# Five-group rings, rounds written out as constants, and table stores issued by two queues in a graph network kernel

## The chip, the cores and the metric

The kernel runs on one NeuronCore of one Trainium2 chip. The time is device microseconds of one execution. Before the change it is 12018.62 us, the median of three runs (12002.51 to 12023.15 us).

## The reference

Four graph layers follow one another on 50,000 nodes of 128 fp32 features and 25,000 edges sorted by destination; after each, the input is added and the rows are layer-normalized. The change lies in the second one, whose core is this (cut):

```python
def prop(z):
    return segment_sum(edge_weight[:, None] * z[src], dst, num_segments=N)
for i in range(5):                       # five inner layers
    z = h @ W[i] + b[i]
    x_start = prop(z)
    xi = h
    for _ in range(5):                   # five propagation rounds
        xi = (prop(xi) + x_start) / 2.9
    out = gamma[i] * (xi - mean(xi)) / sqrt(var(xi) + 1e-5) + beta[i]
    h = where(out > 0, out, 0.01 * out)
return h[seg_ids]                        # seg_ids are all zero here
```

A round of propagation takes the row of each edge's source, weighs it, and adds the rows of edges with the same destination.

## The kernel before

**Tiling.** The 25,000 edges are cut into T = 200 tiles of 125 edges. Four tiles (GR = 4) are a group, so a round has 50 groups, numbered 0 to 49 here; "odd" and "even" are of this number. The first inner layer is computed with scalars only; the loop over l in `over_layers` then does four layers. Each has a turn (`turn_act`, `turn_dve`, `turn_pe`: normalize, leaky step, first state) and five rounds k = 0 to 4. That makes 20 rounds and 4000 gathers. The state of every edge position lies in a table in DRAM (`tabs`): a round reads one table and writes the other.

**One group in a round.** GpSimd issues one indirect DMA for each tile (`l1_gather`, L965), which brings 128 rows of 512 bytes into a slot of the ring `G` of RG = 16 tiles, so four groups. TensorE takes a short matmul for each tile (L1386, two instructions each), whose result is that tile's contribution to the running sum of a segment that began in an earlier tile; each adds one to the semaphore `l_row`. VectorE waits for them and makes the running sums (`running_sums`: a copy, L396, and four steps one after another, L398). TensorE then multiplies each tile by its mask (L1401), and the last of these matmuls adds one to `l_sum`. VectorE waits for `l_sum` and evicts the group from PSUM into the ring `Y` of four groups (L1346; in round k = 4 a copy, L1339, and a square). SyncE stores the group to the other table (`l1_store`, L951, 256 KB). VectorE makes the masks of the next group (L419) right after an eviction.

**What else a round does.** In round k = 0 ScalarE copies groups for a further matmul of each group (L1378, `l_z`), and VectorE adds the bias to it (L1331). In round k = 4 nothing is stored; TensorE transposes (L1397) and forms sums over nodes (L1361, L1363), and ScalarE evicts the transposes (L1355).

**What orders the gathers.** A round's first gather waits until all stores of the round before have landed (`l_tab`). Gathers 0 to 15 then go out back to back. From tile 16 on GpSimd waits once for every eight tiles: tile t waits until (t - 16)/4 + 2 groups are through TensorE and the running sums, so tile 16 waits for groups 0 and 1, tile 24 for 2 and 3, and so on; every one of these waits ends with an odd group.

**Loops.** SyncE, VectorE, ScalarE and TensorE run a round as a hardware loop of 12 passes with four groups in each, and the two groups left over written out behind it (`group_loop`), all of it inside the hardware loop over l. Tile addresses and the values of waits are made in registers. GpSimd's 200 gathers of a round are written out, inside the loop over l.

Of the kernel before, what the change touches and what calls it, by code (L numbers as in the profile page):

```python
# [7 lines left out]
P, D = 128, 128  # L8
# [6 lines left out]
TG = T // 2  # L15
RG = 16
NG = RG // GR
LI = T // RG
LREM = (T - LI * RG) // GR
TP = T + U  # L20
# [15 lines left out]
def build(nc, x0, src, dst, ea, ew, w0, b0, w1, b1, gamma, beta, w2, b2, we, be, coef, linw, linb, asrc, adst, out):  # L36
    assert CHUNKS % SLOTS == 0 and T * TE == E and IT * U == T and LI * RG + LREM * GR == T and NG % 2 == 0 and LREM % 2 == 0 and CHUNKS * NJ == NC_ and CHUNKS % 2 == 0
    ctx = ExitStack()
# [29 lines left out]
    with ctx:  # L68
# [72 lines left out]

        cf = sb("cf", [4, 2, GR * P])
        rows4 = sb("rows4", [4, 2 * D])
# [776 lines left out]

        def slot_uses(q):

            return LI + (1 if q < LREM else 0)
# [19 lines left out]
        def rows_of(tab, tile):  # L943

            return tab.rearrange("(p t) f -> p t f", t=T)[:, bass.ds(tile, GR), :]

        def l1_store(sp, l, k):
            n0 = rounds(l, k + 1)
            for i, q in group_loop(sp):
                sp.wait_ge(l_ev, 2 * n0 + NG * i + q + 2)  # L950
                sp.dma_start(rows_of(tab_out(k), RG * i + GR * q), group_of(Y, q)).then_inc(l_tab[q], 16)  # L951

        def l1_gather(pool, l, k):
            g0 = 2 * rounds(l, k)
            stored = [16 * slot_uses(q) * round_no(l, k + 1) for q in range(NG)]
            steady(pool, *stored)
            for q in range(NG):
                pool.wait_ge(l_tab[q], stored[q])
# [12 lines left out]
        def half(i, q):  # L971

            return NG // 2 * i + q // 2

# [3 lines left out]
        def two_ahead(eng, one, two):  # L978

            for q in range(2):  # L980
                one(0, q)
            for i, q in group_loop(eng):
                if not (isinstance(i, int) and i == LI):
                    one(i + (q + 2) // NG, (q + 2) % NG)
                two(i, q)
# [22 lines left out]
        WV = flatY[:, 2 * T:4 * T].rearrange("p (k t) -> p k t", k=2)  # L1008
        rowbuf = cf[0:1].rearrange("p h f -> p (h f)")
        tile_keep = rowbuf[:, 0:T]  # L1010
# [175 lines left out]
        def scalars_pe(pe):  # L1186
# [58 lines left out]
            for g in range(T // GR):  # L1245
                q = g % NG
                pe.wait_ge(o_cf[q], 16 * (g // NG) + 16)
                if g >= NG:
                    pe.wait_ge(l_xc, g - NG + 1)
                nc.tensor.matmul(bank(q), rows4[0:3, 0:D], Y[0:3, GR * q:GR * q + GR, :].rearrange("p s f -> p (s f)"),  # L1250
                                 start=True, stop=True).then_inc(o_ex, 1)

        def scalars_act(act):
            for g in range(T // GR):
                act.wait_ge(o_ex, g + 1)
                nc.scalar.copy(zt_of(g // NG, g % NG), PS[:, g % NG, :, :]).then_inc(l_xc, 1)

        def turn_act(act, l):
# [3 lines left out]
            def scaled(i, q):  # L1262
                h, f = q % 2, IT * (l - 1) + half(i, q)
                steady(act, f)
                act.wait_ge(l_h[h], f)
                nc.scalar.activation(UR[h][:], zt_of(i, q), ACT.Identity, scale=scol[:, 0:1],
                                     bias=tcol[:, 0:1]).then_inc(l_u[h], 1)

            def kept(i, q):
                h, f = q % 2, IT * (l - 1) + half(i, q)  # L1270
                steady(act, f + 1, f, IT * (l - 1))
# [6 lines left out]
        def turn_dve(dve, l):  # L1278
            def leaky(i, q):
                h = q % 2  # L1280
                dve.wait_ge(l_u[h], IT * (l - 1) + half(i, q) + 1)
# [3 lines left out]
            def first_state(i, q):  # L1285
                h = q % 2
                dve.wait_ge(l_hz[h], IT * (l - 1) + half(i, q) + 1)
                dve.wait_ge(l_tab[q], 16 * (slot_uses(q) * round_no(l, 0) + i))
                nc.vector.tensor_tensor(group_of(Y, q), PS[:, HZB[h], :, :], wide(bias, P, GR),
                                        ALU.add).then_inc(l_ev, 1)  # L1290
            two_ahead(dve, leaky, first_state)

        def turn_pe(pe, l):
            for i, q in group_loop(pe):
                h = q % 2
                pe.wait_ge(l_hc[h], 2 * IT * (l - 1) + half(i, q) + 1)
# [5 lines left out]
        def inner_act(act, l):  # L1302
            for i, q in group_loop(act):
                h, n = q % 2, IT * (l - 1) + NG // 2 * i + q // 2
                steady(act, IT * l, n)
                act.wait_ge(l_hz[h], IT * l)
                act.wait_ge(l_z[h], n)
                nc.scalar.copy(HTR[h][:], zt[:, bass.ds((RG * i + GR * q) * D, GR * D)]
                               .rearrange("p (s f) -> p s f", f=D)).then_inc(l_hc[h], 1)

        def got_before(l, k, slot):

            return (LI + (1 if slot < GR * LREM else 0)) * (NL * (l - 1) + k)

# [4 lines left out]
        def l1_dve(dve, l, k):  # L1319
            g0 = 2 * rounds(l, k)  # L1320
            last = k == NL - 1
            for i, q in group_loop(dve):
                h, g, tile = q % 2, g0 + NG * i + q, RG * i + GR * q
                dve.wait_ge(l_sum, g)
# [3 lines left out]
                if inner(l, k):  # L1328
                    n = IT * (l - 1) + NG // 2 * i + q // 2
                    dve.wait_ge(l_z[h], n + 1)  # L1330
# [11 lines left out]
                else:  # L1342
                    if inner(l, k):
                        dve.wait_ge(l_za[h], n + 1)
                    dve.wait_ge(l_tab[q], 16 * (slot_uses(q) * round_no(l, k + 1) + i))
                    nc.vector.tensor_tensor(group_of(Y, q), PS[:, SUM + h, :, :],  # L1346
# [3 lines left out]
        def last_act(act, l):  # L1350
            with act.Fori(0, IT) as i:
                for h in range(2):
# [13 lines left out]
        def l1_pe(pe, l, k):  # L1366
            g0 = 2 * rounds(l, k)
            last = k == NL - 1
            for i, q in group_loop(pe):
                h, g, tile = q % 2, g0 + NG * i + q, RG * i + GR * q  # L1370
                gl = 2 * IT * l + NG * i + q

                if inner(l, k):
                    n = NG // 2 * i + q // 2
                    pe.wait_ge(l_hc[h], 2 * IT * (l - 1) + IT + n + 1)
# [66 lines left out]
        def over_layers(eng, program):  # L1442

            program(0)
            with eng.Fori(1, NL) as l:
                program(l)

        s_gb, l_rb, l_fin = sem("s_gb"), sem("l_rb"), sem("l_fin")
        with nc.Block() as block:
            @block.sync  # L1450
            def _(sp):
# [4 lines left out]
                def layer(l):  # L1456
                    if isinstance(l, int):
# [4 lines left out]
                    if not isinstance(l, int):  # L1462
# [3 lines left out]
                    if isinstance(l, int):  # L1466
                        scalars_sp(sp)
# [4 lines left out]
                for q in range(NG):  # L1472
                    sp.wait_ge(l_tab[q], 16 * slot_uses(q) * (NL - 1) * NL)

            @block.gpsimd
            def _(pool):
                def layer(l):
                    if isinstance(l, int):
                        scalars_pool(pool)
# [8 lines left out]
            def _(dve):  # L1488
# [8 lines left out]
                def layer(l):  # L1497
                    if isinstance(l, int):

# [35 lines left out]
            def _(act):  # L1535
                def layer(l):
                    if isinstance(l, int):
                        scalars_act(act)
                        return
                    else:  # L1540
                        steady(act, NCOEF * l)
                        act.wait_ge(l_col, NCOEF * l)
                        turn_act(act, l)
                        inner_act(act, l)
                    last_act(act, l)
                over_layers(act, layer)

            @block.tensor
            def _(pe):
                def layer(l):  # L1550
                    if isinstance(l, int):
                        pe.wait_ge(l_wr, 1)
# [822 lines left out]
```

## Time and profile before

| | |
|---|---|
| median of three runs | 12018.62 us |
| the profiled execution: its time | 11995.85 us |
| its span, first to last instruction | 11994.1 us |
| mean granted TensorE clock | 0.687 |
| the five-layer part's four turns and 20 rounds | about 1991 to 9346 us |
| TensorE, VectorE, GpSimd busy | 57%, 52%, 54% of the span |

Busy shares are averages over stages with different limits. A timeline row gives the start in us, the duration in us, the engine, the line, the operation with what it writes and reads, its count, and in brackets how long the engine was idle before it and what ended that. A round lasts from its first gather to the next round's first gather.

### The profile page before, as it was taken

Reading aid. Unit: us, or ns where it says so; the run is one execution under the profiler, and the core shown is the slowest. Engines: PE = TensorE matmul, PEld = TensorE weight load, DVE = VectorE, ACT = ScalarE, POOL = GpSimd, SP = SyncE. Lnnn points to the kernel's source line nnn. Section 1 sums busy time; section 2 is a strip of 40 time slices with the busy share of each in tenths; the row PEclk is TensorE's granted clock in tenths of the full one; section 3 lists DMA queues with packets and bytes.
Section 4 is the critical chain, followed back from the end, with each engine's and each line's share of the span. In section 5 each row is a group of like instructions: output and inputs, shape, how many; then the busy total and the mean of one; then the engine's idle time right before and its main releaser. Section 6 shows DMA issues by size and latency. Waiting matters only on the chain. (4 is left out here: it accounts for less than half of the span.)

```text
span 11994.1 us, 149789 instructions
## 1 busy us (share of the span) xinstructions
PE 6782.4 (57%) x33931; PEld 5074.2 (42%) x33931; DVE 6277.9 (52%) x20811; ACT 1432.6 (12%) x3027; POOL 6513.3 (54%) x6508
## 2 busy tenths in 40 slices
PE   3544547665567656567656667655567266570072
PEld 2333214443356444356443446544346144560051
DVE  5576545555545555545555554555554755550067
ACT  0022003000002000001100000200000500351005
POOL 4667351555643556553455654356554555676646
PEclk8755767766677766667776667776667577785555
DMA  3143001344422344421334431334431511692106
GB/s 121 38 159 122 2 2 54 70 82 83 84 47 65 69 79 84 82 56 40 87 76 83 84 63 30 92 73 84 83 72 31 181 48 52 146 200 37 24 20 267
DMA packets 526027, 950.80 MB, mean 79 GB/s; under 512 B 187011, under 2 KB 269788, under 8 KB 525604
## 3 DMA queue, kind: packets, MB, share of 16 engines
q0 software_dynamic: 192000, 330.22, 18.4%
q1 hardware_dynamic: 316196, 516.19, 13.8%
q10 hardware_dynamic: 17664, 102.61, 2.1%
q8 instruction: 51, 0.84, 0.0%
q14 instruction: 116, 0.95, 0.0%
HBM read 502.28 MB, written 458.64 MB: 80 GB/s over the span
## 5 line engine op out<-in xcount | busy, mean ns | idle before, releaser
L965 POOL DMA_INDIRECT G<-tab,gidx x4000 | 3805.8, 951 | 3554.8 <-issue 1897.5
L1401 PE MATMUL PS<-G,M 128*128 128x128 f32 x8000 | 2131.7, 408 | 1945.6 <-DVE G L396 1626.8
L1401 PEld LDWEIGHTS PS<-G,M 128*128 128x128 f32 x8000 | 1722.9, 276 | 2402.2 <-DVE G L396 1827.1
L1386 PE MATMUL PS<-G,lring 128*1 128x128 f32 x8000 | 1498.3, 348 | 224.9 <-DMA G<-tab,gidx 184.4
L398 DVE SCALAR_TENSOR_TENSOR G<-G,whole,PS 1x128 f32<-1x128 f32 (+1 forms) x3300 | 1103.5, 334 | 823.7 <-issue 128.2
L1346 DVE TENSOR_TENSOR Y<-PS,big 128x512 f32<-128x512 f32 x800 | 553.4, 692 | 1334.0 <-remote 1079.2
L419 DVE TENSOR_SCALAR M<-keyrow,keycol,wccol 128x128 f32 (+1 forms) x4004 | 1135.3, 364 | 29.3 <-issue 8.2
L1386 PEld LDWEIGHTS PS<-G,lring 128*1 128x1 f32 x8000 | 719.6, 100 | 779.7 <-DMA G<-tab,gidx 226.7
L1355 ACT COPY big<-PS 128x512 f32 x200 | 117.0, 585 | 5453.5 <-remote 3647.8
L1397 PE MATMUL PS<-M,G 128*128 128x128 f32 x1600 | 486.3, 401 | 437.9 <-DVE G L396 431.6
L1066 POOL DMA_INDIRECT Y<-pair_d,G x400 | 402.3, 1006 | 359.7 <-DMA pair_d<-UT 207.4
L1397 PEld LDWEIGHTS PS<-M,G 128*128 128x128 f32 x1600 | 376.3, 289 | 503.6 <-DVE G L396 472.1
L1211 PE MATMUL PS<-big 128*128 128x400 f32 x800 | 388.3, 622 | 354.8 <-issue 254.5
L747 ACT ACTIVATE big<-big,nb,rs 128x128 f32<-128x128 f32 x1173 | 461.3, 480 | 482.5 <-POOL nb L738 414.2
L1339 DVE COPY Y<-PS 128x512 f32<-128x512 f32 x200 | 138.3, 692 | 642.0 <-remote 430.0
L398 DVE SCALAR_TENSOR_TENSOR carry<-G,whole,PS 1x128 f32<-1x128 f32 (+1 forms) x1100 | 367.6, 334 | 139.8 <-issue 0.5
L1211 PEld LDWEIGHTS PS<-big 128*128 128x128 f32 x800 | 165.7, 228 | 576.1 <-issue 530.5
L396 DVE COPY G<-carry 1x128 f32<-1x128 f32 (+1 forms) x1100 | 269.4, 245 | 265.3 <-PE PS L1386 155.3
L1331 DVE TENSOR_TENSOR big<-PS,bias 128x512 f32 (+1 forms) x200 | 138.0, 690 | 375.9 <-remote 367.8
L2217 PE MATMUL PS<-ident,AL 128*100 128x128 f32 x8 | 2.0, 426 | 580.6 <-DVE AL L2163 580.6
L1649 POOL DMA_INDIRECT agg<-Y,sidx x200 | 199.3, 996 | 238.0 <-DVE Y L1731 189.1
L1768 PE MATMUL PS<-big,lring 128*1 128x128 f32 x800 | 174.3, 406 | 250.9 <-DVE big L1692 247.3
(498 smaller groups left out, 11639.0 us busy)
## 6 DMA issues: line engine op xcount, KB each, us to landing
tab<-Y SPq DMA_DIRECT2D x1000, 256.0 KB
big<-agg SPq DMA_DIRECT2D x90, 832.0 KB, 12.7
G<-tab,gidx POOLq DMA_INDIRECT x4000
big<-x SPq DMA_DIRECT2D x60, 832.0 KB, 8.8
xt_d<-big SPq DMA_DIRECT2D x30, 858.0 KB, 13.6
x2n<-big ACTq DMA_DIRECT2D x30, 838.5 KB
big<-x2n SPq DMA_DIRECT2D x30, 838.5 KB
agg<-big ACTq DMA_DIRECT2D x30, 832.0 KB
```

The source lines that it names most:

```text
L396: nc.vector.tensor_copy(row0(j), carried).then_inc(made, 1)
L398: nc.vector.scalar_tensor_tensor(carried if jj == GR else row0(j), row0(j - 1), whole[0:1, bass.ds(tile + jj - 1, 1)], local(jj - 1), ALU. ...
L419: return nc.vector.tensor_scalar(M[:, slot, :], keyrow[:, bass.ds(t * P, P)], keycol[:, bass.ds(t, 1)], weights[:, bass.ds(t, 1)], ALU.is_ ...
L747: ins = nc.scalar.activation(X[0:np_, j, 0:D], V[0:np_, j, :], ACT.Identity, scale=rs[0:np_, s, j:j + 1], bias=nb[0:np_, s, j:j + 1])
L965: pool.indirect_dma_start(G[:, t % RG, 0:D], None, tab_in(k), bass.IndirectOffsetOnAxis(ap=gidx[:, t:t + 1], axis=0)).then_inc(l_got[t % R ...
L1066: pool.indirect_dma_start(GS[:, t, :], None, pair_d, bass.IndirectOffsetOnAxis(ap=G2[:, t:t + 1], axis=0)).then_inc(o_got, 16)
L1211: ins = nc.tensor.matmul(bank2(n % 2)[:, j, :], OH[:, 2 * n + j, :], CT, start=True, stop=True)
L1346: nc.vector.tensor_tensor(group_of(Y, q), PS[:, SUM + h, :, :], zt[:, bass.ds(tile * D, GR * D)].rearrange("p (s f) -> p s f", f=D), ALU.a ...
L1386: nc.tensor.matmul(PS[0:1, CAR, j, :], lring[:, GR * h + j:GR * h + j + 1], G[:, s, 0:D], start=True, stop=True).then_inc(l_row, 1)
L1397: ins = nc.tensor.matmul(PS[:, PA + h, j, :], G[:, s, 0:D], M[:, GR * h + j, :], start=True, stop=True)
L1401: ins = nc.tensor.matmul(PS[:, SUM + h, j, :], M[:, GR * h + j, :], G[:, s, 0:D], start=True, stop=True)
L1649: pool.indirect_dma_start(agg, bass.IndirectOffsetOnAxis(ap=sidx[:, j:j + 1], axis=0), Y[:, j, :], None, bounds_check=last_node, oob_is_er ...
```

## The change

The ring `G`, the ring `Y` and their semaphores grow from four groups to five (RG = 20, NG = 5), so that 200 tiles are ten whole turns of the ring and nothing is left over. `group_loop` is a Python loop over all 50 groups, and `over_layers` a Python loop over the layers: every address and every wait value of these rounds is a constant, and there is no hardware loop left in them. The parity h of a group is now (i + q) % 2, since a turn of the ring has an odd number of groups. GpSimd waits at tiles 20, 28, 36 and so on to 196. The stores of rounds k = 0 to 3 go out from SyncE for even groups and from ScalarE for odd ones; in round 0 ScalarE issues them between its copies. Four scratch tiles are moved to make room, and the scalar layer's PSUM banks stay four.

```diff
-RG = 16
+RG = 20
 NG = RG // GR
-        def group_loop(eng):
-            with eng.Fori(0, LI) as i:
-                for q in range(NG):
-                    yield i, q
-            for q in range(LREM):
-                yield LI, q
+        def group_loop():
+            for n in range(T // GR):
+                yield n // NG, n % NG
+        def store_group(eng, l, k, n):
+            i, q = n // NG, n % NG
+            eng.wait_ge(l_ev, 2 * rounds(l, k + 1) + n + 2)
+            eng.dma_start(rows_of(tab_out(k), GR * n), group_of(Y, q)).then_inc(l_tab[q], 16)
         def l1_store(sp, l, k):
-            for i, q in group_loop(sp):
+            for i, q in group_loop():
+                if k >= 0 and (i + q) % 2:
+                    continue
         def l1_gather(pool, l, k):
-                if t >= RG and t % U == 0:
-                    free = g0 + (t - RG) // GR + 2
+                if t >= RG and (t - RG) % U == 0:
+                    free = g0 + min((t - RG) // GR + 2, (T - RG) // GR)
         def inner_act(act, l):
...
+                n = NG * i + q
+                if n >= 3 and n % 2:
+                    store_group(act, l, 0, n - 2)
+            store_group(act, l, 0, T // GR - 1)
+        def stores_act(act, l, k):
+            for n in range(1, T // GR, 2):
+                store_group(act, l, k, n)
-            with act.Fori(0, IT) as i:
+            for i in range(IT):
         def over_layers(eng, program):
-            program(0)
-            with eng.Fori(1, NL) as l:
+            for l in range(NL):
                 program(l)
                         inner_act(act, l)
+                        for k in range(1, NL - 1):
+                            stores_act(act, l, k)
-        ALT = sb("ALT", [TG, 2, HEADS, P])
-        FW = sb("FW", [TG, 2, HEADS, P])
+        ALT = M[0:TG].rearrange("p (g q) i -> p g q i", g=2)
+        FW = Y[0:TG, 0:U, :].rearrange("p (g q) i -> p g q i", g=2)
```

## Rows read from the trace of the kernel before

**Rows 1.** the page's head, span of the profiled execution
```profile
span 11994.1 us, 149789 instructions
```

**Rows 2.** busy time by stretch: one turn and four rounds of layer 1
```profile
core 0: us, PE busy (x) PEld busy (x) DVE busy (x) ACT busy (x) POOL busy (x), PEclk, DMA share, GB/s
1991.00:2064.00 73.00, 58.52 (x403) 49.90 (x401) 63.85 (x102) 62.61 (x97) 0.00 (x0) 0.98 0.48 180
2064.00:2441.00 377.00, 229.75 (x1192) 175.09 (x1192) 201.43 (x599) 29.04 (x47) 190.82 (x201) 0.76 0.35 70
2441.00:2754.00 313.00, 187.81 (x800) 124.70 (x800) 166.11 (x550) 0.00 (x0) 190.69 (x200) 0.66 0.43 84
2754.00:3071.00 317.00, 186.87 (x800) 123.41 (x800) 165.96 (x550) 0.00 (x0) 190.67 (x200) 0.67 0.41 83
...
3384.00:3816.00 432.00, 317.88 (x2014) 288.52 (x2014) 204.09 (x596) 29.25 (x50) 190.96 (x200) 0.74 0.18 31
```

**Rows 3.** timeline of GpSimd, round 1 of layer 1 (start us, us, line)
```profile
2597.33 0.95 POOL L965 DMA_INDIRECT G<-tab,gidx  x1 [2.30 <-issue]
...
2606.12 0.95 POOL L965 DMA_INDIRECT G<-tab,gidx  x1 [0.30 <-issue]
2609.47 0.95 POOL L965 DMA_INDIRECT G<-tab,gidx  x1 [2.40 <-issue]
```

**Rows 4.** timeline of TensorE, same stretch
```profile
2603.47 1.86 PE L1401 MATMUL PS<-G,M 128*128 128x128 f32 x8 [0.91 <-issue]
```

**Rows 5.** timeline of VectorE, same stretch
```profile
2601.47 0.69 DVE L1346 TENSOR_TENSOR Y<-PS,big 128x512 f32<-128x512 f32 x1 [0.62 <-issue]
...
2603.53 1.25 DVE L398 SCALAR_TENSOR_TENSOR G<-G,whole,PS 1x128 f32<-1x128 f32 x3
...
2608.85 0.69 DVE L1346 TENSOR_TENSOR Y<-PS,big 128x512 f32<-128x512 f32 x1 [3.52 <-remote]
```

**Rows 6.** timeline of GpSimd, round 3 of layer 2, around its code pause
```profile
5016.80 0.95 POOL L965 DMA_INDIRECT G<-tab,gidx  x1 [2.31 <-issue]
5019.67 0.95 POOL L965 DMA_INDIRECT G<-tab,gidx  x1 [1.92 <-issue]
...
5037.33 0.95 POOL L965 DMA_INDIRECT G<-tab,gidx  x1 [0.30 <-issue]
5046.03 0.95 POOL L965 DMA_INDIRECT G<-tab,gidx  x1 [7.75 <-PE PS L1401]
```

**Rows 7.** timeline of VectorE, evictions in that same stretch
```profile
5024.78 0.69 DVE L1346 TENSOR_TENSOR Y<-PS,big 128x512 f32<-128x512 f32 x1
...
5041.20 0.69 DVE L1346 TENSOR_TENSOR Y<-PS,big 128x512 f32<-128x512 f32 x1 [7.97 <-remote]
```

**Rows 8.** timeline of GpSimd, start of round 1, layer 1
```profile
2440.95 0.95 POOL L965 DMA_INDIRECT G<-tab,gidx  x1 [17.33 <-issue]
...
2459.83 0.95 POOL L965 DMA_INDIRECT G<-tab,gidx  x1 [0.30 <-issue]
2464.00 0.95 POOL L965 DMA_INDIRECT G<-tab,gidx  x1 [3.21 <-remote]
```

**Rows 9.** timeline of VectorE, end of round 1, layer 1
```profile
2746.47 0.69 DVE L1346 TENSOR_TENSOR Y<-PS,big 128x512 f32<-128x512 f32 x1 [0.74 <-PE PS L1401]
...
2748.34 1.07 DVE L398 SCALAR_TENSOR_TENSOR G<-G,whole,PS 1x128 f32<-1x128 f32 x3
...
2749.99 0.69 DVE L1346 TENSOR_TENSOR Y<-PS,big 128x512 f32<-128x512 f32 x1
```

**Rows 10.** timeline of GpSimd, first gather of round 2, layer 1
```profile
2754.21 0.95 POOL L965 DMA_INDIRECT G<-tab,gidx  x1 [13.66 <-issue]
```

**Rows 11.** timeline of GpSimd, round 0 of layer 1
```profile
2127.63 0.95 POOL L965 DMA_INDIRECT G<-tab,gidx  x1 [0.30 <-issue]
2133.36 0.95 POOL L965 DMA_INDIRECT G<-tab,gidx  x1 [4.78 <-PE PS L1401]
```

**Rows 12.** the branch that closes the loop over layers, TensorE
```profile
L1445 PEldq COMPARE_BRANCH  x4: 76/3336/3723, 3814.9 to 9347.8; - x4
```

More of the change, by code:

```diff
@@ L954, in l1_gather @@
             g0 = 2 * rounds(l, k)
-            stored = [16 * slot_uses(q) * round_no(l, k + 1) for q in range(NG)]
-            steady(pool, *stored)
+            stored = 16 * LI * round_no(l, k + 1)
+            steady(pool, stored)
             for q in range(NG):
-                pool.wait_ge(l_tab[q], stored[q])
+                pool.wait_ge(l_tab[q], stored)
             for t in range(T):
-                if t >= RG and t % U == 0:
-                    free = g0 + (t - RG) // GR + 2
+                if t >= RG and (t - RG) % U == 0:
+                    free = g0 + min((t - RG) // GR + 2, (T - RG) // GR)
                     steady(pool, free, OPS * free + 1)
@@ L981, in two_ahead @@
                 one(0, q)
-            for i, q in group_loop(eng):
-                if not (isinstance(i, int) and i == LI):
+            for i, q in group_loop():
+                if NG * i + q + 2 < T // GR:
                     one(i + (q + 2) // NG, (q + 2) % NG)
@@ L1255, in scalars_act @@
                 act.wait_ge(o_ex, g + 1)
-                nc.scalar.copy(zt_of(g // NG, g % NG), PS[:, g % NG, :, :]).then_inc(l_xc, 1)
+                nc.scalar.copy(zt_of(g // NG, g % NG), PS[:, g % 4, :, :]).then_inc(l_xc, 1)
         def turn_act(act, l):
@@ L1262, in scaled @@
             def scaled(i, q):
-                h, f = q % 2, IT * (l - 1) + half(i, q)
+                h, f = (i + q) % 2, IT * (l - 1) + half(i, q)
                 steady(act, f)
@@ L1269, in kept @@
             def kept(i, q):
-                h, f = q % 2, IT * (l - 1) + half(i, q)
+                h, f = (i + q) % 2, IT * (l - 1) + half(i, q)
                 steady(act, f + 1, f, IT * (l - 1))
@@ L1293, in turn_pe @@
         def turn_pe(pe, l):
-            for i, q in group_loop(pe):
-                h = q % 2
+            for i, q in group_loop():
+                h = (i + q) % 2
                 pe.wait_ge(l_hc[h], 2 * IT * (l - 1) + half(i, q) + 1)
@@ L1302, in inner_act @@
         def inner_act(act, l):
-            for i, q in group_loop(act):
-                h, n = q % 2, IT * (l - 1) + NG // 2 * i + q // 2
+            for i, q in group_loop():
+                h, n = (i + q) % 2, IT * (l - 1) + half(i, q)
                 steady(act, IT * l, n)
@@ L1309, in inner_act @@
                                .rearrange("p (s f) -> p s f", f=D)).then_inc(l_hc[h], 1)
+                n = NG * i + q
[5 more added lines that the diff above has]
+                store_group(act, l, k, n)
         def got_before(l, k, slot):
[L1313 removed]
+            return LI * (NL * (l - 1) + k)
         def inner(l, k):
@@ L1321, in l1_dve @@
             last = k == NL - 1
-            for i, q in group_loop(dve):
-                h, g, tile = q % 2, g0 + NG * i + q, RG * i + GR * q
+            for i, q in group_loop():
+                h, g, tile = (i + q) % 2, g0 + NG * i + q, RG * i + GR * q
                 dve.wait_ge(l_sum, g)
@@ L1328, in l1_dve @@
                 if inner(l, k):
-                    n = IT * (l - 1) + NG // 2 * i + q // 2
+                    n = IT * (l - 1) + half(i, q)
                     dve.wait_ge(l_z[h], n + 1)
@@ L1368, in l1_pe @@
             last = k == NL - 1
-            for i, q in group_loop(pe):
-                h, g, tile = q % 2, g0 + NG * i + q, RG * i + GR * q
+            for i, q in group_loop():
+                h, g, tile = (i + q) % 2, g0 + NG * i + q, RG * i + GR * q
                 gl = 2 * IT * l + NG * i + q
                 if inner(l, k):
-                    n = NG // 2 * i + q // 2
+                    n = half(i, q)
                     pe.wait_ge(l_hc[h], 2 * IT * (l - 1) + IT + n + 1)
@@ L1461, in layer @@
                         bl = b1[bass.ds(l, 1), :].rearrange("a f -> (a f)")
-                    if not isinstance(l, int):
+                    if l:
                         sp.wait_ge(l_ev, 2 * rounds(l, 0) + 1)
```

38 lines of the change are left out of this document (17 added, 21 removed).

## The prediction, made before the change was run

> **What bounds the kernel now.** I read the page first, then the table of busy time by stretch, then the timelines of GpSimd, TensorE and VectorE side by side inside single rounds. The execution that was profiled took 11995.85 us for a span of 11994.1 [rows 1]. The changed part holds four turns and 20 rounds. A turn takes 73 us in which VectorE is busy for 64; round 0 takes 377 us, rounds 1 to 3 take 313 or 317, round 4 takes 432, and in none of these rounds is an engine busy for the whole time: GpSimd's 200 gathers fill 191 us [rows 2].
>
> The reader should lay three timelines on one another. GpSimd issues eight gathers, one each 1.257 us (2597.33 to 2606.12 is seven steps), then stands still and starts again at 2609.47: 3.35 us after the last gather's start. A block of eight so takes 12.14 us, where eight steps would take 10.06 [rows 3]. What does it wait for? TensorE's mask matmuls of the odd group run from 2603.47 for 1.86 us, to 2605.33 [rows 4]. VectorE, too, is ready for that group's eviction at 2605.33 (2608.85 less 3.52 of idling) but starts it at 2608.85, on a release that the profile can only call remote [rows 5]. The even group before it was evicted at 2601.47 after 0.62 us of idling. So the semaphore increments of TensorE come late in the second half of a burst of gathers: at 4.1 us after the burst's first gather one still comes at once, while one that is due at 8.0 comes at 11.5, which is 2.7 past the start of the burst's last gather. GpSimd itself waits for such an increment, so the burst's own length sets the block: seven steps (8.8) plus about 2.7 for the late increment plus 0.65 to start again.
>
> The trace holds its own test of this. Ten times in the 4000 gathers, 392 apart, GpSimd pauses for 1.6 us more; one of these is 5016.80 to 5019.67, 2.87 in place of one step. In that pause the odd group's increment gets through, so GpSimd does not have to wait at its next block and issues 14 more gathers without a stop, to 5037.33 [rows 6]. One eviction starts at 5024.78 and the next only at 5041.20, 16.4 us later [rows 7]. The next burst starts at 5046.03, 29.2 us after 5016.80 for two blocks, where two usual blocks take 24.3. That is 4.9 us lost through a longer burst, and it is why round 2 takes 317 and round 1 takes 313 [rows 2]. Letting GpSimd run ahead does not help here: while it runs, what it will next wait for is held up.
>
> **The ring of five groups.** In a running round nothing moves: a wait still falls on every eighth tile and still asks for an odd group (tile 20 for groups 0 and 1, tile 28 for 2 and 3), so the block stays 12.1 us. What changes is the start. Now 16 gathers go out, the last at 2459.83, and the next at 2464.00, which is 4.17 later and 23.05 after the first [rows 8]. With 20 the last goes out four steps later (5.03 us), and group 1's increment, pending by then, should come with it: the second burst starts at 28.1. All further groups follow 5.0 us later. Below, the cost would be nothing if the increment slipped out by itself between 23 and 25 us; but then GpSimd issues 28 without a stop, which by [rows 6, 7] costs about as much again. I take 5.0 in each of 20 rounds: +100 us; bounds 0 and +150.
>
> At the end of a round the last stretch is 12 gathers in a row (tiles 188 to 199). From group 43's release: before, 45 comes at 12.1, 47 at 24.7 (0.7 + 8.8 of the last burst + 3.1, after 12.1), and 48 and 49 follow in 4.1 and 3.5, since no gather is under way (evictions at 2746.47 and 2749.99 [rows 9]): 32.3. After: 0.7 + 11 steps + 3.1 = 17.6 for group 45, then four groups at about 3.7: 32.4. Term 0.
>
> **The constants.** VectorE's three steps of running sums take 1.25 us in the loop [rows 5] but 1.07 in the two groups already written out [rows 9], where no register instruction stands between a step and its wait; over the three gaps of a chain of four that is about 0.28 us of some 4.4 for a group. Where is it on the path? In rounds 1 to 3 it is not: it brings the odd group's matmuls forward inside the stretch in which their increment is held. In round 0 the restart comes 5.73 us after the last gather (2127.63 to 2133.36 [rows 11]), since there the short matmuls' increments are what is held, and the running sums and mask matmuls come after them. There it counts: 0.28 x 22 restarts x 4 rounds = -25 us. In round 4 the tail is TensorE's own matmuls: 0. Lower bound: all 20 rounds, -123 us. Turns: VectorE is busy for 64 of 73 us [rows 2]: 0.
>
> **Two store queues.** The stores are no limit: from the last eviction of a round, 2749.99, to the next round's first gather, which waits for all of them, is 4.2 us [rows 9, 10], and a ring slot is asked for again only two blocks later, 24 us. In round 0 ScalarE's store of group n - 2 stands ahead of its copy for group n + 1, but that copy is needed only after group n's matmuls. Term 0; what a second queue could change is at most part of the 4.2 us in 16 rounds, so within 20 us either way.
>
> **Code.** Straight code must be streamed. The nearest row is GpSimd's pause, 1.6 us in 392 gathers and their waits, some 490 instructions [rows 6]. In a round like 1 TensorE issues 800 loads and 800 matmuls and VectorE 550 operations [rows 2], with their waits about 40 and 20 for a group: over 1000 groups, at that rate, some 120 pauses. Half of each block is waiting anyway; I take 0, with +200 us (120 x 1.6) as the upper bound. The branch over layers takes TensorE 3.3 us [rows 12], under which VectorE computes the layer's coefficients: 0, at best -10.
>
> The Trainium skill speaks against my sign here. "Runtime: NRT & Kernel Launch", section "Instruction fetch mechanics", says that refills in straight code are mostly hidden, that a taken branch out of the window stalls the fetch, and that unrolling is therefore preferred. The trace agrees that such a branch costs 3.3 us, but there is one of it for each layer; GpSimd's pause stands in straight code. By the rule alone the sum would have no term for code and about -10 for branches.
>
> **Sum.** +100 - 25 = +75 us on 11995.9, so 12071 for an execution like the profiled one. The median of the runs is 22.8 us above it; on that scale I predict 12095 us.
>
> **Rivals.**
> (A) Long bursts. With two chains shorter by 0.3 us or more before it, the odd group's increment is pending from about 7 us into the burst and no longer from 8.0, and may slip out before the ninth step at 10.06. Then GpSimd runs 16 at a time in rounds 1 to 3: 15 steps (18.9) + 3.9 + one group of 3.5 + 0.7 = 27.0 for two blocks in place of 24.3, as in [rows 6, 7]. 2.7 x 11 x 12 rounds = +356: 12450 us. For it: increments do slip out singly. Against it: in rounds 1 to 3 none was seen to.
> (B) The other side, faster: the same slip comes just behind 10.06. Then each restart comes up to 2.1 us sooner. At half of that, 1.05 x 22 x 12 = -277: 11820 us. It decides the sign from 75/(22 x 20) = 0.17 us for each restart on. Against it: nearly unbroken gathers are what holds the increments.
> (C) The wait is one for room after all, and the ring opens it: rounds fall to 200 steps plus 17 us, 268: -45 x 12, -109 x 4, -164 x 4, together about -1630, so 10390 us. [Rows 6, 7] speak against it.
> (D) Code streaming costs near its bound: 12300 us.
> (E) The deeper ring brings nothing and costs nothing: within 24 us of 12019.
>
> **Chances.** My forecast 0.35, A 0.20, B 0.20, C 0.05, D 0.09, E 0.11. The likeliest one's own range is 12040 to 12170. From 11900 to 12480 it leaves out C, B's lower half and a little above A: 0.2. A measurement of this kernel tells 0.2% (24 us) from no change. Faster 0.25, same 0.11, slower 0.64.
>
> **What would show it.** The second burst of a round starts about 28 us after its first gather (right) or at 23 to 25 (the increment slipped out). Blocks in rounds 1 to 3 stay at 12.1 us; pairs of 27 mean A, 10.1 to 11.5 mean B or C. VectorE's three running-sum steps take 1.07 us everywhere. Round 0's restarts come 5.4 us after a last gather. The gap from last eviction to next first gather stays near 4.2. Pauses of over 1 us on TensorE or VectorE in straight code would mean D. I am wrong if TensorE's held increments depend on something that constants change, and not on running gathers.

## The result and the profile after

The changed kernel takes 12133.03 us (median of four runs, 12092.98 to 12146.76) where the kernel before, run again beside it, takes 12020.89: a ratio of 1.0089, 95% interval 1.0061 to 1.0116. It is slower by 0.9%. The forecast was 12095, on the slower side, so the time and the sign came out as forecast. The two traces show that the way there was largely another one.

The table splits both spans at the starts of first gathers and first and last evictions. Each entry is a sum over the four layers, in us. Two experiments of the next section stand beside it; they ran on another chip, where the kernel before takes 12061 us.

| | before | changed | five groups alone | constants alone |
|---|---|---|---|---|
| up to the first turn | 1991.7 | 2003.6 | 2008.2 | 2003.6 |
| 4 turns | 293.2 | 273.9 | 288.4 | 272.6 |
| 4 rounds k = 0 | 1520.2 | 1313.5 | 1507.0 | 1319.7 |
| 12 rounds k = 1 to 3 | 3781.3 | 4171.3 | 3926.2 | 4144.4 |
| 4 rounds k = 4 | 1722.2 | 1632.1 | 1726.6 | 1641.6 |
| 3 passages from a round 4 to a turn | 37.3 | 34.3 | 37.6 | 36.4 |
| after the last eviction | 2648.1 | 2662.4 | 2687.5 | 2704.1 |
| span | 11994.1 | 12091.2 | 12181.5 | 12122.4 |

Rounds 1 to 3 lose 390 us. Round 0 wins 207, round 4 wins 90, the turns 19. With 3 us less in the passages and 26 more in the stages around, that makes the span's 97. Of the 26 nothing can be said: those stages have hardly changed, and in them kernels with the very code of before scatter too (1991.7 to 2014.0 ahead of the turns, 2648.1 to 2655.9 behind). Kernels on the other chip take 2688 to 2704 behind, so spans should be compared by stage there.

The page's head and the table by stretch (one turn, round 0, two rounds of the middle, round 4 of layer 1) show it beside [rows 1, 2]: the round that took 313 us takes 345.

```profile
span 12091.2 us, 120096 instructions
```
```profile
core 0: us, PE busy (x) PEld busy (x) DVE busy (x) ACT busy (x) POOL busy (x), PEclk, DMA share, GB/s
2003.00:2073.00 70.00, 58.55 (x403) 49.84 (x402) 62.38 (x102) 60.64 (x97) 0.10 (x1) 0.96 0.51 189
2073.00:2400.00 327.00, 216.20 (x1192) 166.94 (x1192) 196.46 (x599) 29.04 (x47) 191.58 (x200) 0.78 0.41 81
2400.00:2745.00 345.00, 163.85 (x800) 110.40 (x800) 165.35 (x550) 0.00 (x0) 190.94 (x200) 0.69 0.39 77
...
3440.00:3845.00 405.00, 319.87 (x1990) 290.41 (x1990) 202.22 (x595) 29.19 (x50) 194.72 (x200) 0.71 0.19 33
```

**A round in the middle.** The timeline of GpSimd in round 1 of layer 1, which answers to [rows 3]. The bracket is its idle time before the gather.

```profile
2444.19 1.01 POOL L964 DMA_INDIRECT G<-tab,gidx  x1 [9.15 <-issue]
...
2454.36 0.95 POOL L964 DMA_INDIRECT G<-tab,gidx  x1 [0.30 <-issue]
...
2463.15 0.95 POOL L964 DMA_INDIRECT G<-tab,gidx  x1 [0.30 <-issue]
2469.73 0.95 POOL L964 DMA_INDIRECT G<-tab,gidx  x1 [5.63 <-PE PS L1407]
```

At 2454.36 the ninth gather follows without a stop: the wait ahead of it was already fulfilled. So 16 go out in a row, the last at 2463.15, and the next starts 25.5 us after 2444.19. That is a short one: the median of such a pair is 27.3 us in the 12 rounds, where before two blocks took 24.3. All 12 rounds run so from their first gather on, with 28 gathers in the first burst and 16 in nearly all that follow. VectorE and TensorE in the same stretch, which answers to [rows 4, 5]:

```profile
2443.18 0.69 DVE L1352 TENSOR_TENSOR Y<-PS,big 128x512 f32<-128x512 f32 x1 [0.60 <-PE PS L1407]
...
2447.26 0.69 DVE L1352 TENSOR_TENSOR Y<-PS,big 128x512 f32<-128x512 f32 x1 [0.30 <-issue]
...
2449.24 1.08 DVE L397 SCALAR_TENSOR_TENSOR G<-G,whole,PS 1x128 f32<-1x128 f32 x3
...
2450.89 0.69 DVE L1352 TENSOR_TENSOR Y<-PS,big 128x512 f32<-128x512 f32 x1
...
2462.63 0.69 DVE L1352 TENSOR_TENSOR Y<-PS,big 128x512 f32<-128x512 f32 x1 [5.54 <-remote]
```
```profile
2449.28 1.58 PE L1407 MATMUL PS<-G,M 128*128 128x128 f32 x8 [1.09 <-DVE M L418]
```

The odd group's matmuls end at 2450.86, 6.7 us into the burst, and its eviction follows at once. In the kernel before they ended 8.0 us into it, and the eviction had to wait until 11.5 [rows 3 to 5]. Now GpSimd passes its next wait, and the groups after that are held up instead: the next eviction comes 11.74 us later, at 2462.63 (the median is 15.5). From the kernel before, the eviction that let GpSimd start the burst of [rows 3]:

```profile
2596.70 0.69 DVE L1346 TENSOR_TENSOR Y<-PS,big 128x512 f32<-128x512 f32 x1 [3.97 <-remote]
```

Over all of rounds 1 to 3 the two kernels part sharply. Before, 256 odd groups' matmuls ended 7 to 9 us into a burst, and every one of their evictions came at 11.4 to 11.6. In the changed kernel 126 ended at 6.5 to 7.0, and each of their evictions came before 8.6, ahead of the ninth gather at 10.06; the median delay was 0.5 us.

**Round 0.** All engines near a restart, round 0 of layer 1; it answers to [rows 11].

```profile
2134.08 1.08 DVE L397 SCALAR_TENSOR_TENSOR G<-G,whole,PS 1x128 f32<-1x128 f32 x3 [2.42 <-DMA big<-agg]
2134.44 0.95 POOL L964 DMA_INDIRECT G<-tab,gidx  x1 [0.30 <-issue]
...
2136.97 0.69 DVE L1352 TENSOR_TENSOR Y<-PS,big 128x512 f32<-128x512 f32 x1 [1.36 <-PE PS L1407]
...
2137.67 0.95 POOL L964 DMA_INDIRECT G<-tab,gidx  x1 [2.27 <-PE PS L1407]
```

The running sums begin at 2134.08, while the burst is still going out, and the restart comes 3.2 us after the last gather instead of 5.73. In the kernel before, those of the group that GpSimd waits for began 2.9 us behind the burst's last gather, which went out at 2127.63 [rows 11]:

```profile
2130.50 1.25 DVE L398 SCALAR_TENSOR_TENSOR G<-G,whole,PS 1x128 f32<-1x128 f32 x3 [0.81 <-DMA big<-agg]
```

A block takes 12.1 us instead of 14.7.

**Between rounds.** The last eviction of round 1 and the first gather of round 2 (answering to [rows 9, 10]) lie 3.52 us apart, before 4.22. The median of the 16 such gaps is 3.52 us, and was 3.58; the 4.22 was one of the long ones:

```profile
2741.66 0.69 DVE L1352 TENSOR_TENSOR Y<-PS,big 128x512 f32<-128x512 f32 x1
```
```profile
2745.18 0.95 POOL L964 DMA_INDIRECT G<-tab,gidx  x1 [16.57 <-DMA tab<-Y]
```

### The profile page after: what moved, and what is told of

It is laid out like the page before. It is cut to its first block and busy times, and to the rows that moved or that the text cites. A ratio compares the mean times of both kernels' runs of the same rounds, so it can differ in the third digit from the quotient of the medians.

```text
span 12091.2 us, 120096 instructions
## 1 busy us (share of the span) xinstructions
PE 6512.5 (54%) x33931; PEld 4939.0 (41%) x33931; DVE 6242.4 (52%) x20811; ACT 1425.4 (12%) x3027; POOL 6527.6 (54%) x6508
## 3 DMA queue, kind: packets, MB, share of 16 engines
q0 software_dynamic: 192000, 330.22, 18.3%
q8 instruction: 215, 3.52, 0.1%
## 5 line engine op out<-in xcount | busy, mean ns | idle before, releaser
L1407 PE MATMUL PS<-G,M 128*128 128x128 f32 x8000 | 1952.3, 382 | 2497.6 <-issue 1297.3
L1407 PEld LDWEIGHTS PS<-G,M 128*128 128x128 f32 x8000 | 1584.7, 265 | 2901.9 <-issue 1531.7
L1392 PE MATMUL PS<-G,lring 128*1 128x128 f32 x8000 | 1387.8, 329 | 192.0 <-DMA G<-tab,gidx 188.0
L418 DVE TENSOR_SCALAR M<-keyrow,keycol,wccol 128x128 f32<-128x128 uint8 x4004 | 1126.4, 351 | 0.0
L1392 PEld LDWEIGHTS PS<-G,lring 128*1 128x1 f32 x8000 | 678.9, 95 | 672.5 <-issue 228.0
L1361 ACT COPY big<-PS 128x512 f32<-128x512 f32 x200 | 117.2, 586 | 5744.5 <-PE PS L1403 5239.8
L1367 PE MATMUL PS<-ends,Y 128*128 128x2 f32 x1632 | 323.2, 268 | 0.0
L438 POOL DMA_INDIRECT G<-in_x,ridx x200 | 198.7, 994 | 227.9 <-DVE ridx L508 95.4
```

What stands on the lines that cost most here:

```text
L418: return nc.vector.tensor_scalar(M[:, slot, :], keyrow[:, bass.ds(t * P, P)], keycol[:, bass.ds(t, 1)], weights[:, bass.ds(t, 1)], ALU.is_ ...
L1367: nc.tensor.matmul(PS[:, ACC1, 0, 0:2], Y[:, GR * h + j, :], here, start=False, stop=False, skip_group_check=True)
L1392: nc.tensor.matmul(PS[0:1, CAR, j, :], lring[:, GR * h + j:GR * h + j + 1], G[:, s, 0:D], start=True, stop=True).then_inc(l_row, 1)
L1407: ins = nc.tensor.matmul(PS[:, SUM + h, j, :], M[:, GR * h + j, :], G[:, s, 0:D], start=True, stop=True)
```

## The experiments

Each run's ratio is to the kernel before on the same chip, with its 95% interval. Three chips were used; on them the kernel before takes 12061 us (*ring_only*, *const_only*, *one_queue*, *landed2*), 12009 (*watch*, *plain*, *landed2_loops*, *landed2_four*) and 12233 (*dve_loops*, *pe_loops*, *nap*, *nap_small*).

**1 to 3. The parts of the change.** *ring_only* is the kernel before with the five-group rings; the constants and the second queue are left out. An odd number of groups needs a loop over two turns of the ring:

```diff
-RG = 16
-NG = RG // GR
-LI = T // RG
+RG = 20
+SL = RG // GR
+NG = 2 * SL
+LI = T // (2 * RG)
...
-            with eng.Fori(0, LI) as i:
+            with eng.Fori(0, LI - 1) as i:
                 for q in range(NG):
                     yield i, q
-            for q in range(LREM):
-                yield LI, q
+            for q in range(NG):
+                yield LI - 1, q
```

> The kernel before with the ring of five groups alone: hardware loops (four passes of ten groups, the last ten groups written out), one store queue. Theory C (the constants cause the long bursts, the shorter chains let an odd group's increment slip out before the next wait): rounds 1 to 3 keep blocks of 12.1 us, their second burst starts 28 us after the first gather instead of 23, each such round takes about 318 instead of 315, round 0 keeps blocks of 14.6; the time is 12020 to 12130 us. Theory R (the ring causes them, because 20 gathers at the start give group 1's increment more time to come before the first wait): the first wait of rounds 1 to 3 falls at tile 28, then bursts of 16 with 27.3 us for each, rounds of about 347 us; with round 0 as before the time is about 12019 + 12 x 32 = 12400 us, and if round 0 goes to 330 us as well, 12210.

Measured: 12194.12 us, ratio 1.0117 (1.0100 to 1.0134), above the expected range. Rounds 1 to 3 keep blocks of 12.1; theory R falls. Their second burst starts 28.5 us after the first gather (before 23.0), as in round 2 of layer 1:

```profile
2809.32 0.95 POOL L961 DMA_INDIRECT G<-tab,gidx  x1 [0.30 <-issue]
2813.97 0.95 POOL L961 DMA_INDIRECT G<-tab,gidx  x1 [3.70 <-issue]
```

These rounds take 327.2 us, 12.1 more than before, while 3 to 5 were expected. The start costs 5.5 of them. About 6.0 belong to this experiment's own loop: three blocks in a round, those that begin with tiles 52, 92 and 132, one for each turn of the loop, mostly take 14.3 instead of 12.1; the cause is open. The rest has a lesson of its own. The last ten groups of a round are written out here (tiles 160 to 199), and there a burst of 16 begins at tile 172 in 9 of the 12 rounds, where two blocks then take about 27.4 us; in the part that runs as a loop there is none, but for those that follow GpSimd's rare pause. So within one kernel and with one ring the long bursts come where the loop is missing. They cost 2.7 us a round; the end of a round gives back some 1.6. Round 0 takes 376.8 (before 380.1).

*const_only* is the changed kernel with the old ring; only the two queues and the constants are left of the change.

```diff
-RG = 20
+RG = 16
...
+LREM = (T - LI * RG) // GR
```

> The changed kernel with a ring of four groups again: constants everywhere and two store queues, but 16 tiles in flight and waits at tiles 16, 24, 32. Theory C (the constants cause the long bursts): bursts of 16 in rounds 1 to 3 although the first burst has 16 gathers, 27 us for two blocks, rounds 1 to 3 about 345 us; round 0 at 12.1 us a block. Time 12150 to 12250 us. Theory R (the ring causes them): rounds 1 to 3 keep blocks of 12.1 us or less and take 313 us, and if round 0 keeps the 12.1-us blocks of the changed kernel the time is about 12130 less 390 = 11740 us; if the 12.1 in round 0 is the ring's as well, about 11950.

Measured: 12115.74 us, ratio 1.0045 (1.0029 to 1.0062), somewhat less than theory C expected. The long bursts are here, with a ring of four groups, and so are the gains of rounds 0 and 4 (table above). Gathers of round 1, layer 1:

```profile
2441.11 0.95 POOL L969 DMA_INDIRECT G<-tab,gidx  x1 [2.46 <-issue]
...
2459.94 0.95 POOL L969 DMA_INDIRECT G<-tab,gidx  x1 [0.30 <-issue]
2468.54 0.95 POOL L969 DMA_INDIRECT G<-tab,gidx  x1 [7.65 <-PE PS L1412]
```

*one_queue* is the changed kernel with every store issued by SyncE.

```diff
-                if k >= 0 and (i + q) % 2:
-                    continue
...
-                n = NG * i + q
-                if n >= 3 and n % 2:
-                    store_group(act, l, 0, n - 2)
-            store_group(act, l, 0, T // GR - 1)
...
-                        for k in range(1, NL - 1):
-                            stores_act(act, l, k)
```

> The changed kernel with all table stores issued by SyncE again. Theory C and theory R alike: the second queue does nothing, rounds 1 to 3 stay at 347 us and round 0 at 328, time within 30 us of the changed kernel's 12133. Theory S (ScalarE's waits and stores change how the increments get through): rounds 1 to 3 return to blocks of 12.1 us, time about 11750, or round 0 returns to 14.6 us a block, time about 12340.

Measured: 12172.56 us, ratio 1.0100 (1.0083 to 1.0117), which overlaps the changed kernel's. Rounds 1 to 3 take 348.0 us (347.6 with two queues), round 0 takes 328.1 (328.4). The second queue does nothing.

**4 and 5. Whose constants?** In *dve_loops* and *pe_loops* const_only has one engine's rounds back in hardware loops.

```diff
         def l1_dve(dve, l, k):
...
-            for i, q in group_loop():
+            for i, q in group_loop(dve):
```

> The kernel with constants and a ring of four groups (const_only), but VectorE's 20 rounds are hardware loops again; TensorE, SyncE and ScalarE keep their constants. Theory V (VectorE's chain of running sums, 1.07 us for three steps instead of 1.25, is what brings the odd group's increment forward): the loops undo the long bursts, rounds 1 to 3 return to about 315 us and round 0 to about 378, time near before, 0.995 to 1.005. Theory P (TensorE's register instructions and waits matter): nothing changes against const_only, rounds 1 to 3 stay at 345 us, round 0 at 330, time 1.0045 of before.

> The mirror image: constants and a ring of four groups, but TensorE's 20 rounds are hardware loops again and VectorE keeps its constants. Theory V: rounds 1 to 3 stay at 345 us and round 0 at 330, time 1.0045 of before. Theory P: rounds 1 to 3 return to 315 us and round 0 to 378. If each engine has a share in it, both kernels lie between, with part of the bursts at 16.

Measured: dve_loops 12127.4 us, ratio 0.9902 (0.9872 to 0.9932); pe_loops 12251.3, ratio 1.0010 (0.9992 to 1.0028). The chip of these runs was slower (before: 12233.5), so they are read against nap_small below, which ran with them and whose rounds 1 to 3 behave like const_only's. Rounds 1 to 3 take 346.3 us there, 333.7 with TensorE in loops and 319.9 with VectorE in loops; four rounds 0 take 1405, 1452 and 1502. VectorE's loops undo all of the long bursts (those left are the six behind GpSimd's pause, as before), TensorE's some: in pe_loops bursts of 8 and of 16 are mixed within a round, 164 and 50. So both engines' constants count, VectorE's more; theory V has the larger part right. For round 0 the comparison is weaker: nap_small's four take 85 us more than const_only's 1319.7, and whether the memset or the chip does that is open. That dve_loops is 1% faster than before on its chip has no explanation here, since before has no trace from that chip; its mean granted clock is 0.672 to 0.678 there, against 0.684 to 0.689 on the two others, and dve_loops has 0.686 to 0.691.

pe_loops also shows that the moment at which the matmuls end is not all that decides. Of its odd groups whose matmuls ended 6.5 to 7.0 us into a burst, 72 of 123 were evicted before 10.06 us, where in the changed kernel all 126 were. What else counts is open.

**6. Who is late?** *watch* is the kernel before with an observer.

```diff
+        def watch_act(act, l, k):
+            for i, q in group_loop(act):
+                g = 2 * rounds(l, k) + NG * i + q + 1
...
+                act.wait_ge(l_sum, g)
+                nc.scalar.copy(seen[:], ones[:, 0:1]).then_inc(l_seen, 1)
```

> The kernel before, with an observer: in rounds 1 to 3 ScalarE, idle there, also waits for each l_sum increment and then copies one column of 128 x 1. Theory I (TensorE's increment is late for everybody): ScalarE's copy for an odd group starts within 0.3 us of VectorE's eviction, 2.7 us after the start of the burst's last gather, and 3 us or more after the modelled end of the matmuls. Theory V (VectorE is what is held, by GpSimd's gathers): ScalarE's copy starts within 0.5 us of the matmuls' end, 3 us ahead of the eviction. Time within 30 us of before.

Measured: one run of 12022.12 us. All engines around an odd group's eviction:

```profile
2604.03 1.41 PE L1412 MATMUL PS<-G,M 128*128 128x128 f32 x6 [0.31 <-issue]
...
2605.88 0.95 POOL L967 DMA_INDIRECT G<-tab,gidx  x1 [0.30 <-issue]
2608.61 0.19 ACT L1320 COPY seen<-ones 128x1 f32<-128x1 f32 x1 [7.41 <-remote]
2608.63 0.69 DVE L1357 TENSOR_TENSOR Y<-PS,big 128x512 f32<-128x512 f32 x1 [3.06 <-remote]
...
2609.26 0.95 POOL L967 DMA_INDIRECT G<-tab,gidx  x1 [2.42 <-issue]
```

The matmuls end at 2605.44. ScalarE, which has nothing else to do, sees it at 2608.61, VectorE at 2608.63, GpSimd at 2609.26. All 600 of ScalarE's copies in these rounds start within 0.22 us of VectorE's eviction. The increment is late for everybody: theory I. Since the ends of matmuls are modelled, it stays open whether the increment or the last matmul itself comes late.

**7. Gathers or their data?** *plain* replaces the indirect gathers, so that its rows are not those of the reference.

```diff
-                pool.indirect_dma_start(G[:, t % RG, 0:D], None, tab_in(k), bass.IndirectOffsetOnAxis(
-                    ap=gidx[:, t:t + 1], axis=0)).then_inc(l_got[t % RG], 16)
+                pool.dma_start(G[:, t % RG, 0:D], tab_in(k).rearrange("(p t) f -> p t f", t=T)[:, t, :]).then_inc(l_got[t % RG], 16)
```

> The changed kernel with every one of the 4000 indirect gathers replaced by a plain copy of as many rows and bytes (128 rows of 512 bytes, in the table's order, so other rows than the reference's) on the same queue of GpSimd. Theory G (issuing gathers one behind another on GpSimd is what holds the increments): if the issue of a plain copy is as long as a gather's, the blocks stay; if it is shorter, the ring fills in a few us and GpSimd stands still, the increments come at once, groups follow each other every 4 us and rounds 1 to 3 take about 210 us. Theory T (the traffic of rows into the ring holds them): bursts of held increments remain although GpSimd issues faster, and rounds 1 to 3 stay at 300 us or more.

Measured: 9086.92 us in one run. The queue of GpSimd's gathers moves the same 330.22 MB. A copy's issue takes 0.54 us instead of 0.95, and rounds 1 to 3 take 186.6 us, 3.6 for a group, with VectorE as the bound. What decides is the beginning of a round, where GpSimd issues long enough to compare. Twelve of its copies from 2295.74 on (21 follow one another there), then TensorE and VectorE:

```profile
2295.74 6.45 POOL L964 DMA_DIRECT2D G<-tab  x12 [1.47 <-issue]
```
```profile
2298.69 1.57 PE L1406 MATMUL PS<-G,M 128*128 128x128 f32 x8 [0.47 <-DVE G L395]
```
```profile
2300.30 0.69 DVE L1351 TENSOR_TENSOR Y<-PS,big 128x512 f32<-128x512 f32 x1
```

Matmuls that end at 2300.26 release their eviction at 2300.30, in the middle of GpSimd's copies, 9.8 us after the round's first one. It is so everywhere: in rounds 1 to 3 the first 28 copies take 14 to 16 us, most of them back to back, and all 800 evictions of rounds 0 to 3 start 0.04 us after their matmuls end. So plain copies on the same queue do not hold the increments; indirect gathers do. Which part of an indirect gather does it, its longer issue on GpSimd or its scattered rows, plain does not separate, since it changes both.

**8 to 12. A stop on purpose.** *landed2* is the changed kernel, where GpSimd waits at every eighth tile until the last gather but one has landed. *landed2_loops* does the same to the kernel before, *landed2_four* to const_only (at tiles 8, 16 and so on).

```diff
+                if t >= U and (t - RG) % U == 0:
+                    s = (t - 2) % RG
+                    pool.wait_ge(l_got[s], 16 * (LI * round_no(l, k) + (t - 2) // RG) + 16)
```

> The changed kernel, where GpSimd also waits at tiles 12, 20, 28 and so on until gather t - 2 has landed, so that every eighth step is longer by about 1 us. If TensorE's increments are held only while gathers run back to back, this short stop lets them out: no burst is longer than eight gathers (twelve at the start), blocks of rounds 1 to 3 take 11.1 to 12.4 us in place of 27.3 for two, and the time is 11650 to 11850 us. If the increments are held by something else (the number of tiles in flight, the stores, data on the DMA queues), bursts of 16 with a small stop in them remain and the time is 12130 or above.

> The kernel before, loops and ring of four kept, with the landing waits alone: at tiles 8, 16, 24 and so on GpSimd also waits until gather t - 2 has landed. Theory H (the increments come out in any short stop of the gathers, the length of the chains does not matter then): rounds 1 to 3 fall from 315 to about 300 us and round 0 from 380 to about 330, the time is 11500 to 11750 us. Theory C2 (the stop is worth something only where the chains have been made short by constants): rounds 1 to 3 stay between 310 and 325, time 11950 to 12150 us.

> Constants and two store queues, ring of four groups, landing waits at tiles 8, 16, 24 and so on. If the fifth group costs its 5 us at each start and about as much at the end, this is faster than the kernel with five groups and landing waits (11531 us, 0.956 of before) by up to 10 us in each round, so 11350 to 11500 us. If the fifth group helps once the increments are no longer held, it is slower, 11550 to 11700.

Measured: landed2 11530.84 us, ratio 0.9562 (0.9536 to 0.9589), better than expected; landed2_loops 11908.77, ratio 0.9909 (0.9891 to 0.9927); landed2_four 11370.75, ratio 0.9455 (0.9434 to 0.9476). The gathers of landed2_four around one such stop, in round 1 of layer 1:

```profile
2448.14 0.95 POOL L974 DMA_INDIRECT G<-tab,gidx  x1 [0.30 <-issue]
2450.65 0.99 POOL L974 DMA_INDIRECT G<-tab,gidx  x1 [1.55 <-issue]
```

A stop of 1.55 us, and the step is 2.51 instead of 1.26; over all stops of rounds 1 to 3 the median step is 2.75. Blocks take 11.6, rounds 1 to 3 take 297.9 us, round 0 320.6; against const_only rounds 1 to 3 give back 570 us in all. The time between a group's last matmul and its eviction adds up to 10.5 us a round, where it was 84 in const_only and 92 before. With loops the stop brings little (310.2 and 373.9 us, and the delays still add up to 44 a round). Theory H is wrong; rounds 1 to 3 lie in C2's range, but the time is 41 us below it. Blocks of rounds 1 to 3 stay at 12.0 us there. The five-group ring costs some 4.7 us in each of rounds 1 to 3 here too (302.6 in landed2, 297.9 in landed2_four, on two chips). This kernel, constants, four groups and the stop, beats both kernels of the case by more than 5%.

*nap* and *nap_small* put a memset in place of the stop:

```diff
+                if t and t % U == 0:
...
+                    nc.gpsimd.memset(nap[:], 0.0).then_inc(l_nap, 1)
```

> Constants and a ring of four groups (const_only), with a memset of 128 x 512 on GpSimd ahead of every eighth gather in place of the landing wait, about half a us by the rate of GpSimd's other operations. Theory G (it is gathers in a row that hold TensorE's increments, not a busy GpSimd): the memset lets them out like the landing wait, rounds 1 to 3 take 285 to 300 us, blocks 10.7 to 11.6, time 11250 to 11450. Theory B (GpSimd must stand still): bursts of 16 stay, two blocks take about 28, time 12150 or more.

> As nap, with a memset of 128 x 128, some 0.15 to 0.3 us. It tells how short a stop is enough. If half a us is already more than needed, rounds 1 to 3 are shorter than nap's by up to 7 us (blocks 10.4 to 11.3). If the stop must last until the last gather's rows have landed, bursts of 16 come back, rounds 1 to 3 take 330 to 350 us and the time is above 12000.

Measured: nap 12210.68 us, ratio 0.9986 (0.9960 to 1.0012); nap_small 12252.65, ratio 1.0013 (0.9995 to 1.0032). The bursts of 16 stay: rounds 1 to 3 take 342.5 and 346.3 us. GpSimd in nap:

```profile
2566.75 0.95 POOL L975 DMA_INDIRECT G<-tab,gidx  x1 [0.30 <-issue]
2567.70 0.57 POOL L969 MEMSET nap<- 128x512 f32 x1
2568.44 0.96 POOL L975 DMA_INDIRECT G<-tab,gidx  x1 [0.16 <-issue]
```

The memset of 0.57 us starts right behind the gather, so the step grows only from 1.26 to 1.69 (in nap_small to 1.34). That is too short: my expectation for nap was wrong, and of the two for nap_small the second came true. It does not tell whether a longer memset would do, or whether GpSimd must stand still; that was not tried.

## Why the prediction came out right, point by point

- **What bounds the kernel**: right. TensorE's increments come late while indirect gathers run (watch, plain), and breaking the run of gathers ends most of the delay where constants are in place (landed2_four). Running ahead costs time: pairs of 27.3 in place of 24.3. One pause of GpSimd's makes round 2 of layer 1 longer than round 1 by 3.9 us (317.1 against 313.2), a little less than the 4.9 read for two blocks.
- **The ring, +5.0 us in each of 20 rounds**: the later start is right where the bursts stay short; in ring_only the second burst moved from 23.0 to 28.5 us in rounds 1 to 3, from 25.3 to 30.8 in round 0 and from 27.5 to 32.9 in round 4. But rounds 0 and 4 did not become 5 us longer there (376.8 against 380.1, 431.7 against 430.6): for these eight rounds the step from a later start to a longer round failed, and what takes the 5 us back is open. In the changed kernel rounds 1 to 3 had no restart there at all: in round 1 of layer 1 GpSimd went straight through to the 28th tile and stood until 44.1. On top of the constants the fifth group costs 2.2 us in each of those rounds (347.6 against 345.4, on two chips; one_queue, on the second one, takes 348.0), some 27 in all, and nothing in round 0 (1313.5 against 1319.7).
- **The constants in rounds 1 to 3, 0**: this step failed, and rival A, at 0.20, is what happened there. It forecast pairs of 27.0 and +356 us; measured were 27.3 and +390, of which const_only shows 363. Its sum holds too: after the last of 16 gathers the next comes 8.5 us later in the median, where it had 3.9 + 3.5 + 0.7 = 8.1. I had sized the constants by VectorE's three steps alone, 0.28 us for a group. But the odd group's matmuls now end 6.6 us into a burst instead of 7.9 (medians of the restarts in rounds 1 to 3), which is 1.3 less. From the eviction that lets GpSimd start to the even group's there are 3.63 us, where before had 4.53: 0.9. From there to the end of the odd group's matmuls there are 3.61 us instead of 3.88: 0.3. The burst itself starts 0.70 us after that eviction instead of 0.63, the remaining 0.1. In the two stretches shown these are 4.08 (2443.18 to 2447.26) against 4.77 us (2596.70 to 2601.47), 3.60 against 3.86, and 1.01 against 0.63; the shown restart is later than most. With VectorE alone in loops (dve_loops) the 3.63 are 4.50 and the 6.6 are 7.9 again, so most of it is VectorE's. The increment is hardly held any more, and GpSimd runs on. Why one that is due 1.3 us sooner escapes is not shown (see pe_loops).
- **The constants in round 0, -25**: wrong in size. Four rounds gave 207 us. I had taken it that the short matmuls' increments would still be held, with the running sums behind them. They now get through in time, and only the last hold is left, as in the old rounds 1 to 3: 12.1 us instead of 14.7, 22 times in each of four rounds, is 229. That this comes from the constants and not from the ring is shown by const_only (200 us); that it is this wait is read from the two traces alone.
- **Round 4, +20, and turns, 0**: wrong. They gave 90 and 19 us, and const_only alone gives 81 and 21; loops on either engine bring round 4 back (1733 and 1727 against 1631 in nap_small). Of the 22.5 us that each round 4 wins, 10.5 come in its first 48 gathers and 12.8 in the next 140. So the prediction's step that its path is TensorE's own matmuls, which the constants do not touch, failed; which wait gets shorter is open.
- **Two store queues, 0**: right (one_queue). The gap between rounds was 3.6 to 4.4 and is 3.5 to 4.0; the 4.2 that the prediction took for it was above the median of 3.6.
- **Code, 0**: right. Plain's rounds 1 to 3 run the same straight code in 186.6 us, which is 50 groups of 3.6 and a start of about 7; that leaves nothing for pauses of TensorE and VectorE. GpSimd's rare pause is still there. By "Instruction fetch mechanics" in the Trainium skill's "Runtime: NRT & Kernel Launch" refills in straight code are mostly hidden, and the trace agrees. The branch over layers is gone from TensorE, and the three passages to a turn are shorter by 3 us in all.
- **The sum**: +75 forecast, +97 in the profiled executions. The agreement is a coincidence: +390 for long bursts stands against 316 us of gains in rounds 0 and 4 and in the turns. The likeliest case of the forecast, short bursts everywhere, did not occur.

## What to carry to other kernels

Where one engine's completions are held up while another issues, a wait that is fulfilled in time can be worse than one that is not: ask what the waiting engine does next if it does not have to wait. A faster chain may change the mode of the whole loop instead of its length, so look for the moment that decides (here whether an increment is out before the ninth gather) and compare it with the step that one shortens. And a forecast that adds up should be held against each stage, not against the total.

## What the runs showed of the hardware

- During indirect gathers in a row (one each 1.26 us) TensorE's semaphore increments reached ScalarE, VectorE and GpSimd about 3 us late, the first two at the same moment and GpSimd's next gather 0.6 us behind (watch); with plain copies on the same queue all 800 evictions started 0.04 us after the matmuls' end. With constants a stop of 1.55 us every eight gathers cut these delays from 84 to 10.5 us a round; a step longer by only 0.43 us did not (85 in nap).
- VectorE's chain for a group of four tiles runs at 3.60 us with constants when nothing is held (plain). The same stretch right after a restart took 3.63 us with constants and 4.53 in hardware loops (medians). Its three dependent steps of running sums took 1.08 and 1.25 us.
- ScalarE's or SyncE's queue made no difference to 256 KB stores of this kernel.
